# The switched-attention layer of a fused block: its weights are split inside its own pipeline, TensorE's small products stand in five groups, and the row peak is negated where it is taken

## The chip, the cores and the metric

The kernel runs on one core of one Trainium2 chip. The metric is the device time of one execution in microseconds (us). The engines are named as the profile names them: PE is TensorE's matmuls and PEld its loads of the stationary operand, DVE is VectorE, ACT is ScalarE, POOL is GpSimd, SP is the engine whose queue issues the DMAs. Each engine takes its own instructions in order, and they wait for each other by semaphores.

## The reference, cut to what matters

The program is four gated layers of attention and feed-forward on 128 sequences of 64 rows with 128 features. The change lies in the last of the eight stages, a switched attention with 8 heads and 8 experts per head, of which each row takes two:

```python
def _get_sel_gate(x, w, route_scale):
    raw = jnp.einsum('bsd,ed->bse', x, w).reshape(B, S, H, E)
    probs = jax.nn.sigmoid(raw)
    vals, idx = jax.lax.top_k(probs, K)
    vals = vals / jnp.clip(vals.sum(-1, keepdims=True), 1e-09) * route_scale
    return (jax.nn.one_hot(idx, E) * vals[..., None]).sum(-2)
gate_v, gate_o = _get_sel_gate(x, sel_v_w, rs), _get_sel_gate(x, sel_o_w, rs)
q = jnp.einsum('bsd,hpd->bhsp', x, q_w.reshape(H, P, D))
k = jnp.einsum('bsd,hpd->bhsp', x, k_w.reshape(H, P, D))
v = jnp.einsum('bshep,bshe->bhsp', jnp.einsum('bsd,hedp->bshep', x, v_w), gate_v)
att = jax.nn.softmax(jnp.einsum('bhqp,bhkp->bhqk', q, k) * SCALE, axis=-1)
ctx = jnp.einsum('bhqk,bhkp->bqhp', att, v)
out = jnp.einsum('bshep,hepd->bsd', ctx[:, :, :, None, :] * gate_o[..., None], o_w)
...
x = x + jnp.tanh(g_ffn[3]) * _L3_ffn_ref(_layernorm(x), ...)
```

All eight experts of a head are computed and then weighted by the gates, of which six are zero.

## The kernel before, in words

The 8192 rows are 64 tiles of 128 rows (two sequences each). Before the pipeline, `prepare_switch` (a block of its own) loads the weights and makes what the pipeline keeps in SBUF: the product of the query and key weights per head (`sw_pair`), the turned routing weights (`sw_sel`), and for the v and o weights (8 heads x 8 experts each) a high part, rounded to the format that TensorE multiplies in one pass, and a low part, the rest. ACT makes the high part (line 1712), DVE subtracts it (line 1728).

Then `switch_attention` runs the tiles through a software pipeline: `straight` writes, for each turn, every stage for the tile that is `lag` turns behind. So a turn of PE holds the eight v units of one tile, the eight o units of the tile before it, and between them the small products of three tiles. **A unit** (line 2123) is one head: six matmuls of 128x512, three (high x high, high x low, low x high) into bank `ps_sw_a` for experts 4 to 7 and three into `ps_sw_d` for experts 0 to 3; each has two buffers, so unit n needs the buffers of unit n-2 back. ACT weights the four experts of `ps_sw_a` (`sw_scaled`, line 1911), DVE those of `ps_sw_d` in two halves, the mixes (line 2025), and POOL adds the two up (lines 1850 and 1855 for v, 1874 and 1877 for o). The o units of a tile need its context product, which needs all eight v.

The small products of a turn: `turn_x` (line 2131, turns the normalised rows), the turning of the softmax rows in two halves (line 2138), the routing logits (line 2143), `pair_keys` in two halves (line 2152), the scores (line 2176) and the context (line 2165).

DVE's other work stands between the mixes by the table `between`, one entry behind each of the 32 half mixes of a turn: `R[0]` to `R[19]` are the twenty steps of the routing (`R[15]` adds the two largest values per head, 128x16; `R[16]` clips that sum from below, a tensor-scalar op of 128x16; `R[17]` inverts it, `R[18]` and `R[19]` make the gates), `peak` takes the row maximum of the scores, `shifts` turns it into the bias of the exponential, `low_ctx` and `front` belong to the context and to the next normalisation. Half mix h0 and h1 of o unit 2 are called o2h0 and o2h1 below.

Of the kernel before, what the change touches and what calls it, by code (L numbers as in the profile page):

```python
# [1660 lines left out]
RANK = 20  # L1661

def prepare_switch(k, A, C):

    nc = k.nc
    W = {}
    for n in ("v", "o"):
        W[n] = {part: k.sb(f"sw_{n}_{part}", [P, SH, SE, P], F32R) for part in ("high", "low")}  # L1670
    W["pair"] = k.sb("sw_pair", [P, SH, P])
    W["sel"] = k.sb("sw_sel", [P, P])
    W["route"] = k.sb("sw_route", [P, 2, SH])
    with k.scope():
        raw = k.sb("swp_raw", [P, 2, SH, P])
        sel = k.sb("swp_sel", [P, P])
        staged = k.sb("swp_staged", [P, 3, 2, SE, P])
        rs = k.sb("swp_rs", [P, 1])
        ps = [k.psum(f"swp_pair{n}", [P, 4, P]) for n in range(2)]
        ps_sel = k.psum("swp_sel", [P, P])  # L1680
        q = k.sems("swp", "small", "pair_ps", "sel_ps", "kept", "high", "low")
        weights_in = [k.sem(f"swp_weights_in{n}") for n in range(SH)]
        with nc.Block() as block:
            @block.sync
            def _(sp):
                for n, m in enumerate(("q_w", "k_w")):
                    sp.dma_start(raw[:, n], A[f"L3_ffn_{m}"].rearrange("(h p) d -> p h d", p=P)).then_inc(q["small"], 16)
                for n, m in enumerate(("sel_v_w", "sel_o_w")):
                    sp.dma_start(sel[n * S:(n + 1) * S], A[f"L3_ffn_{m}"]).then_inc(q["small"], 16)
                sp.dma_start(rs[:], on_all(A["L3_ffn_route_scale"], 1)).then_inc(q["small"], 16)  # L1690
                for h in range(SH):
                    if h >= 3:
                        sp.wait_ge(q["low"], 2 * (h - 2))
                    for m, n in enumerate(("v", "o")):
                        src = A[f"L3_ffn_{n}_w"][h * SE:(h + 1) * SE].rearrange("e i o -> i e o")
                        sp.dma_start(staged[:, h % 3, m], src).then_inc(weights_in[h], 16)

            @block.tensor
            def _(pe):
                pe.wait_ge(q["small"], 80)  # L1700
                for h in range(SH):
                    m = pe.matmul(ps[h // 4][:, h % 4], raw[:, 1, h], raw[:, 0, h], start=True, stop=True)
                m.then_inc(q["pair_ps"], 1)
                pe.transpose(ps_sel, sel[:], C["ident"][:]).then_inc(q["sel_ps"], 1)

            @block.scalar
            def _(act):
                act.preload_act_table(ACT.Exp)
                for h in range(SH):
                    act.wait_ge(weights_in[h], 32)  # L1710
                    for m, n in enumerate(("v", "o")):
                        act.activation(W[n]["high"][:, h], staged[:, h % 3, m], ACT.Copy).then_inc(q["high"], 1)

            @block.vector
            def _(dve):
                dve.wait_ge(q["pair_ps"], 1)
                for n in range(2):
                    dve.tensor_copy(W["pair"][:, 4 * n:4 * n + 4], ps[n]).then_inc(q["kept"], 1)
                dve.wait_ge(q["sel_ps"], 1)
                dve.tensor_copy(W["sel"][:], ps_sel).then_inc(q["kept"], 1)  # L1720
                ones = C["ones"][:, 0:SH]
                dve.tensor_scalar(W["route"][:, 0], ones, rs[:], None, ALU.mult).then_inc(q["kept"], 1)
                dve.tensor_scalar(W["route"][:, 1], ones, rs[:], C["gates"][:, 7:8], ALU.mult, ALU.mult)\
                    .then_inc(q["kept"], 1)
                for h in range(SH):
                    for m, n in enumerate(("v", "o")):
                        dve.wait_ge(q["high"], 2 * h + m + 1)
                        dve.tensor_tensor(W[n]["low"][:, h], staged[:, h % 3, m], W[n]["high"][:, h].bitcast(F32),
                                          ALU.subtract)\
                            .then_inc(q["low"], 1)  # L1730
    return W
# [502 lines left out]
```

## Time and profile before

| | |
|---|---|
| median of 3 runs | 3305.38 us (3305.01 to 3305.64) |
| the profiled execution | 3302.39 us, its span 3300.6 us |
| PE busy | 2948.8 us, 89% of the span |
| DVE busy | 2788.3 us, 84% |
| ACT busy | 2349.0 us, 71% |
| POOL busy | 2311.0 us, 70% |
| preparation block of the last stage | 1331.6 to 1372.0 us of the span |
| its pipeline of 64 tiles | 1372.0 us to the end |

Times of the trace count from the start of the span. A busy share is an average over stages with different limits, so the stage of the change is looked at by itself. PE's matmuls overlap in the trace: what one costs is the distance to the next one's start, not its length.

### The profile page before, as it was taken

To read this page: it belongs to the slowest core of one execution; us is meant where nothing else is said; L and a number is where in the kernel's file an instruction comes from. 1 tells how busy PE (TensorE), PEld (TensorE's weight loads), DVE (VectorE), ACT (ScalarE), POOL (GpSimd) and SP (SyncE) were. 2 spreads that over 40 slices of the span, in tenths; PEclk is the share of its full clock that TensorE was granted. 3 is DMA by queue.
4 is the path that set the end of the run, shared out by engine and by line. 5 is a ranking of instruction groups with operands and counts; after the bars stand their busy time and mean duration, and the time that the engine had idled before them with its cause. 6 is when DMAs were issued, how large, how long until landed. Compare 5 with 4: busy or idle time off the path is not lost.

```text
span 3300.6 us, 78474 instructions
## 1 busy us (share of the span) xinstructions
PE 2948.8 (89%) x24593; PEld 2204.8 (67%) x24606; DVE 2788.3 (84%) x9096; ACT 2349.0 (71%) x7533; POOL 2311.0 (70%) x3108
## 2 busy tenths in 40 slices
PE   5639997289668999499999999999999999999998
PEld 5526775167345777377777777777777777777776
DVE  4369997599898998588989889898989899898987
ACT  2275665777796666477777777777777777777776
POOL 1179997565696665167777777777777777777777
PEclk9999998599678999699999999999999999999999
DMA  3000000022000110400000000000000000000000
GB/s 103 22 9 18 16 17 7 16 76 73 1 1 19 31 31 26 125 7 9 7 9 8 8 7 9 9 8 8 8 8 9 8 7 9 9 8 7 9 8 5
DMA packets 132957, 63.71 MB, mean 19 GB/s; under 512 B 20416, under 2 KB 132160, under 8 KB 132544
## 3 DMA queue, kind: packets, MB, share of 16 engines
q1 hardware_dynamic: 132544, 58.70, 6.4%
q8 instruction: 199, 3.26, 0.4%
q14 instruction: 214, 1.75, 0.2%
HBM read 41.82 MB, written 8.45 MB: 15 GB/s over the span
## 4 chain that ended last, share of the span: by engine, by line
PE 57%; POOL 0%; DVE 0%; ACT 0%; issue 0%; DMA 0%; POOLq 0%; SPq 0%; DVEq 0%; ACTq 0%
PE ps_sw_a L2123 23%; PE ps_sw_d L2123 22%; PE ps_sw_w L2165 4%; PE ps_sw_w L2152 3%; PE ps_sw_s L2138 2%; PE ps_sw_s L2176 2%; PE ps_sw_m L2143 1%; PE ps_sw_m L2131 0%; ACT sw_scaled L1911 0%; DVE sw_v_part L2025 0%; POOL sw_o_rest L1874 0%; POOL sw_o_rest L1877 0%; DMA sw_x<-scratch_x 0%; POOL sw_o_rest L1870 0%; POOL sw_o_pair L1886 0%
## 5 line engine op out<-in xcount | busy, mean ns | idle before, releaser
L1911 ACT ACTIVATE sw_scaled<-ps_sw_a,sw_gate_o 128x128 f32<-128x128 f32 x2048 | 621.6, 446 | 251.6 <-PE ps_sw_a L2123 244.0
L1911 ACT ACTIVATE sw_scaled<-ps_sw_a,sw_gate_v 128x128 f32<-128x128 f32 x2048 | 598.9, 450 | 200.6 <-PE ps_sw_a L2123 200.5
L2025 DVE SCALAR_TENSOR_TENSOR sw_o_part<-ps_sw_d,sw_gate_o,sw_o_part 128x128 f32<-128x128 f32 x1920 | 555.7, 340 | 60.5 <-PE ps_sw_d L2123 59.5
L1850 POOL TENSOR_TENSOR sw_v_pair<-sw_v_part,sw_scaled 128x256 f32<-128x256 f32 x512 | 379.4, 741 | 153.9 <-DVE sw_v_part L2025 88.2
L2025 DVE SCALAR_TENSOR_TENSOR sw_v_part<-ps_sw_d,sw_gate_v,sw_scaled 128x128 f32<-128x128 f32 x1024 | 305.0, 339 | 128.2 <-PE ps_sw_d L2123 108.4
L1874 POOL TENSOR_TENSOR sw_o_rest<-sw_o_rest,sw_scaled 128x256 f32<-128x256 f32 x384 | 285.6, 744 | 155.1 <-ACT sw_scaled L1911 117.8
L2025 DVE SCALAR_TENSOR_TENSOR sw_v_part<-ps_sw_d,sw_gate_v,sw_v_part 128x128 f32<-128x128 f32 x1024 | 305.6, 340 | 0.0
L1877 POOL TENSOR_TENSOR sw_o_rest<-sw_o_rest,sw_scaled 128x256 f32<-128x256 f32 x384 | 283.4, 738 | 30.1
L1855 POOL TENSOR_TENSOR sw_v<-sw_v_pair 128x128 f32<-128x128 f32 x512 | 244.0, 477 | 40.1
L981 POOL TENSOR_TENSOR at_key_wide<-at_keyT,c_half_heads 128x1024 f32<-128x1024 f32 x128 | 242.7, 1896 | 4.3 <-ACT at_keyT L1078 4.3
L2123 PE MATMUL ps_sw_a<-sw_v_high,sw_xT_high 128*128 128x512 f32 x512 | 236.4, 462 | 0.1
L2123 PE MATMUL ps_sw_a<-sw_o_high,sw_ctx_high 128*128 128x512 f32 x512 | 214.6, 419 | 0.6 <-ACT sw_scaled L1911 0.6
L2123 PE MATMUL ps_sw_d<-sw_o_high,sw_ctx_high 128*128 128x512 f32 x512 | 207.6, 406 | 0.0
L2123 PE MATMUL ps_sw_d<-sw_v_high,sw_xT_high 128*128 128x512 f32 x512 | 206.9, 404 | 0.0
L2123 PE MATMUL ps_sw_a<-sw_v_low,sw_xT_high 128*128 128x512 f32 x512 | 202.7, 396 | 0.0
L2123 PE MATMUL ps_sw_a<-sw_v_high,sw_xT_low 128*128 128x512 f32 x512 | 202.7, 396 | 0.0
L2123 PE MATMUL ps_sw_d<-sw_v_low,sw_xT_high 128*128 128x512 f32 x512 | 202.3, 395 | 0.0
L2123 PE MATMUL ps_sw_a<-sw_o_low,sw_ctx_high 128*128 128x512 f32 x512 | 201.7, 394 | 0.0
L2123 PE MATMUL ps_sw_d<-sw_v_high,sw_xT_low 128*128 128x512 f32 x512 | 201.6, 394 | 0.0
L2123 PE MATMUL ps_sw_d<-sw_o_low,sw_ctx_high 128*128 128x512 f32 x512 | 201.3, 393 | 0.0
L2123 PE MATMUL ps_sw_d<-sw_o_high,sw_ctx_low 128*128 128x512 f32 x512 | 200.3, 391 | 0.0
L2123 PE MATMUL ps_sw_a<-sw_o_high,sw_ctx_low 128*128 128x512 f32 x512 | 200.2, 391 | 0.0
(324 smaller groups left out, 8582.0 us busy)
## 6 DMA issues: line engine op xcount, KB each, us to landing
at_ctxT<-ctx_T SPq DMA_DIRECT2D x128, 64.0 KB, 1.8
re_values<-in_ctx SPq DMA_DIRECT2D x128, 64.0 KB, 2.4
x<-in_x SPq DMA_DIRECT2D x16, 256.0 KB, 3.5
l_ctx<-in_ctx SPq DMA_DIRECT2D x16, 256.0 KB, 2.9
re_ctx<-in_ctx SPq DMA_DIRECT2D x16, 256.0 KB, 3.2
scratch_x<-x SPq DMA_DIRECT2D x64, 64.0 KB, 1.8
swp_staged<-in_L_ffn_v_w SPq DMA_DIRECT2D x8, 512.0 KB, 5.6
swp_staged<-in_L_ffn_o_w SPq DMA_DIRECT2D x8, 512.0 KB, 7.0
```

The lines of the kernel that those rows point to most:

```text
L981: pool.tensor_tensor(key_wide[:, s], keyT[:, s].unsqueeze(1).broadcast_to([P, HALF, P]), C["half_heads"][:].unsqueeze(2).broadcast_to([P, ...
L1850: pool.tensor_tensor(v_pair[:, h % 2], v_part[:, h], scaled[:, h % 4, 2:4], ALU.add)\
L1855: pool.tensor_tensor(v[:, h], v_pair[:, h % 2, 0], v_pair[:, h % 2, 1], ALU.add).then_inc(q["v"], 1)
L1874: pool.tensor_tensor(o_rest[:, 0:2], o_rest[:, 0:2], scaled[:, h % 4, 0:2], ALU.add)\
L1877: pool.tensor_tensor(o_rest[:, 2:4], o_rest[:, 2:4], scaled[:, h % 4, 2:4], ALU.add)\
L1911: act.activation(scaled[:, h % 4, e], ps_a[h % 2][:, e], ACT.Copy, scale=gates[:, s, h, HALF_E + e:HALF_E + e + 1]).then_inc(a_scaled[kind ...
L2025: dve.scalar_tensor_tensor(out=acc[:, e % 2], in0=ps_d[h % 2][:, e], scalar=gates[:, s, h, e:e + 1], in1=before, op0=ALU.mult, op1=ALU.add ...
L2123: m = pe.matmul(bank, lhs[a], w[b][:, h, experts], start=c == 0, stop=c == 2)
L2138: m = pe.matmul(ps_s[t, h], probs[t, s, h], C["ident"][t, t], start=True, stop=True)
L2152: m = pe.matmul(ps_w[n][:, h * P:(h + 1) * P], W["pair"][:, 4 * n + h], xT[:, s], start=True, stop=True)
L2165: m = pe.matmul(ps_w[b][:, h * S:(h + 1) * S], v[t, h], probs_T[t, h], start=True, stop=True)
L2176: m = pe.matmul(ps_s[t], xT[:, s, t], uT[:, :, t], start=True, stop=True)
```

## The change

1. `prepare_switch` is gone. The same weights are loaded, rounded and subtracted inside the pipeline's block. The key and routing products come first; the v weights follow in eight pieces at the end of turn 1 (ACT `round_v`, DVE `low_v`), behind the first tile's scores and exponentials; the o weights in sixteen half pieces between the v units of turns 2 and 3 (`round_o`, `low_o`). Buffers that the pipeline does not use yet hold the raw weights.
2. PE's small products: the two halves of the softmax rows' turning stand together behind `turn_x`, the logits together with the first half of `pair_keys`. Five groups stand between units where there were six.
3. The factor of the softmax is multiplied into `sw_pair`; `peak` writes the negated maximum directly, and the `shifts` op goes.
4. The table `between`: `R[0]` to `R[10]` stand one slot later, `R[11]` moves to the o units, and `R[15]`, `R[16]` move from ahead of `peak` to the slot that `shifts` leaves.

```diff
-def prepare_switch(k, A, C):
...
+        raw_pair = scaled[:].rearrange("p (m a) e d -> p m (a e) d", m=2)
+        raw_sel = y[:, 0]
+        raw_v = [v_part[:, 0:4].rearrange("p h b d -> p (h b) d"), v_part[:, 4:8].rearrange("p h b d -> p (h b) d"), v[:],
...
+        raw_o = [o_part[:].rearrange("p a b d -> p (a b) d"), o_pair[:].rearrange("p a b d -> p (a b) d"), o_rest[:],
+                 spare[:]]
...
+                def fetch_v():
+                    sp.wait_ge(prep["pair_ps"], 1)
+                    for h in range(SH):
+                        if h >= 5:
+                            sp.wait_ge(low["v"], h - 4)
+                        src = A["L3_ffn_v_w"][h * SE:(h + 1) * SE].rearrange("e i o -> i e o")
+                        sp.dma_start(raw_v[h % 5], src).then_inc(raw_in["v"][h % 5], 16)
...
+                straight([(0, fetch), (1, only_first(fetch_v)), (1, only_first(fetch_o(0, 4))), (2, fetch_residual),
+                          (2, only_first(fetch_o(4, 10))), (3, only_first(fetch_o(10, 16))), (4, store)])
...
+                        if i == 0 and h == 0 and kind == "v":
+                            act.wait_ge(low["v"], SH)
...
-                                       scale=float(P) ** -0.5, accum_out=total[:, s, h:h + 1]).then_inc(q["exp"], 1)
+                                       accum_out=total[:, s, h:h + 1]).then_inc(q["exp"], 1)
...
+                stages = [step for st in stages for step in
+                          ([st, (2, round_o(vs.index(st))), (3, round_o(SH + vs.index(st)))] if st in vs else [st])]
+                straight(stages + [(1, round_v(h)) for h in range(SH)])
...
+                        dve.tensor_scalar(W["pair"][:, 4 * n:4 * n + 4], ps_w[n].rearrange("p (h t) -> p h t", h=4),
+                                          float(P) ** -0.5, None, ALU.mult).then_inc(prep["kept"], 1)
...
+                        dve.tensor_tensor(W["v"]["low"][:, h], raw_v[h % 5], W["v"]["high"][:, h].bitcast(F32), ALU.subtract)\
+                            .then_inc(low["v"], 1)
...
-                    dve.tensor_reduce(top[:], ps_s, AX.X, ALU.max).then_inc(q["top"], 1)
-
-                def shifts(i, s, rd):
-                    dve.wait_ge(q["top"], i + 1)
                     if not first(i, 2):
                         dve.wait_ge(q["exp"], SH * (i - 1))
-                    dve.tensor_scalar(shift[:, s], top[:], -float(P) ** -0.5, None, ALU.mult).then_inc(q["shift"], 1)
+                    dve.tensor_reduce(shift[:, s], ps_s, AX.X, ALU.max, negate=True).then_inc(q["shift"], 1)
...
-                    "v": [[], [], [(2, sums(0))], [(2, sums(1))], [(2, sums(2))], [], *R[0:5], R[5] + R[6], R[7],
-                          R[8] + R[9], R[10], R[11]],
-                    "o": [R[12], R[13] + R[14], R[15] + R[16], [(1, peak)], [(1, shifts)], R[17], R[18],
+                    "v": [[], [], [(2, sums(0))], [(2, sums(1))], [(2, sums(2))], [], [], *R[0:5], R[5] + R[6], R[7],
+                          R[8] + R[9], R[10]],
+                    "o": [R[11], R[12], R[13] + R[14], [(1, peak)], R[15] + R[16], R[17], R[18],
...
-                stages = vs[:2] + [(1, turn_x), turns[0], vs[2], turns[1], (1, logits), vs[3], vs[4], (1, pair_keys(0))]
-                stages += [vs[5], (1, pair_keys(1)), vs[6], vs[7], os[0], (1, scores), os[1], (2, context)]
+                stages = vs[:2] + [(1, turn_x)] + turns + vs[2:4] + [(1, logits), (1, pair_keys(0)), vs[4], vs[5]]
+                stages += [(1, pair_keys(1)), vs[6], vs[7], os[0], (1, scores), os[1], (2, context)]
```

On DVE, in every turn of the pipeline, this stood around `peak` (line 2077); each row of line 2025 is one half mix, and the rows from the first one here are o1h0, o1h1, o2h0, o2h1:

```order
L2025 SCALAR_TENSOR_TENSOR sw_o_part<-ps_sw_d,sw_gate_o,sw_o_part 128x128 x2
L2050 TENSOR_TENSOR sw_m_sum<-sw_m_m 128x16
L2051 TENSOR_SCALAR sw_m_clip<-sw_m_sum 128x16
L2025 SCALAR_TENSOR_TENSOR sw_o_part<-ps_sw_d,sw_gate_o,sw_o_part 128x128 x2
L2077 TENSOR_REDUCE sw_top<-ps_sw_s 128x8
L2025 SCALAR_TENSOR_TENSOR sw_o_part<-ps_sw_d,sw_gate_o,sw_o_part 128x128 x2
L2083 TENSOR_SCALAR sw_shift<-sw_top 128x8
L2025 SCALAR_TENSOR_TENSOR sw_o_part<-ps_sw_d,sw_gate_o,sw_o_part 128x128 x2
```

And this stands there in the changed kernel, from o1h0 on (its lines are numbered anew: 2048 are the mixes, 2105 the peak):

```order
L2048 SCALAR_TENSOR_TENSOR sw_o_part<-ps_sw_d,sw_gate_o,sw_o_part 128x128 x2
L2071 TENSOR_TENSOR sw_r_sel<-sw_r_sel 128x128
L2072 TENSOR_TENSOR sw_chosen<-sw_r_p,sw_r_sel 128x128
L2048 SCALAR_TENSOR_TENSOR sw_o_part<-ps_sw_d,sw_gate_o,sw_o_part 128x128 x2
L2105 TENSOR_REDUCE sw_shift<-ps_sw_s 128x8
L2048 SCALAR_TENSOR_TENSOR sw_o_part<-ps_sw_d,sw_gate_o,sw_o_part 128x128 x2
L2073 TENSOR_TENSOR sw_m_sum<-sw_m_m 128x16
L2074 TENSOR_SCALAR sw_m_clip<-sw_m_sum 128x16
L2048 SCALAR_TENSOR_TENSOR sw_o_part<-ps_sw_d,sw_gate_o,sw_o_part 128x128 x2
```

So the sum and the clip of the routing moved from between o1h0 and o1h1 to between o2h0 and o2h1.

On PE, behind the second v unit of every turn, this stood before (the softmax rows' turning is line 2138, the logits are line 2143; the six unit matmuls between them are v unit 2):

```order
L2131 MATMUL ps_sw_m<-c_ident,sw_xhat 128x128
L2138 MATMUL ps_sw_s<-c_ident,sw_probs 64x64 x8
L2123 MATMUL ps_sw_a<-sw_v_high,sw_xT_high 128x512
L2123 MATMUL ps_sw_a<-sw_v_low,sw_xT_high 128x512
L2123 MATMUL ps_sw_a<-sw_v_high,sw_xT_low 128x512
L2123 MATMUL ps_sw_d<-sw_v_high,sw_xT_high 128x512
L2123 MATMUL ps_sw_d<-sw_v_low,sw_xT_high 128x512
L2123 MATMUL ps_sw_d<-sw_v_high,sw_xT_low 128x512
L2138 MATMUL ps_sw_s<-c_ident,sw_probs 64x64 x8
L2143 MATMUL ps_sw_m<-sw_sel,sw_xT 128x128
```

The changed kernel has in the same place the turning in one piece, with the logits two units later (the rows of v units 2 and 3 stand between these two pieces):

```order
L2156 MATMUL ps_sw_m<-c_ident,sw_xhat 128x128
L2163 MATMUL ps_sw_s<-c_ident,sw_probs 64x64 x16
L2148 MATMUL ps_sw_a<-sw_v_high,sw_xT_high 128x512
```

```order
L2170 MATMUL ps_sw_m<-sw_sel,sw_xT 128x128
L2181 MATMUL ps_sw_w<-sw_xT,sw_pair 128x128 x4
L2148 MATMUL ps_sw_a<-sw_v_high,sw_xT_high 128x512
```

One group of small products between units is gone per turn: the second half of the turning no longer stands by itself behind unit 2.

## Rows read from the trace of the kernel before

**Rows 1.** Busy time by stretch: PE, PEld, DVE, ACT, POOL, clock, DMA, GB/s.

```profile
1331.00:1372.00 41.00, 4.00 (x17) 3.60 (x17) 20.60 (x21) 17.32 (x17) 0.00 (x0) 0.50 0.91 232
...
2000.00:2300.00 300.00, 300.00 (x1842) 227.74 (x1842) 270.37 (x962) 228.89 (x896) 229.40 (x355) 1.00 0.03 8
```

**Rows 2.** Line 244, once per tile, in 1600:3200: lengths (ns), first, last start.

```profile
L244 DVE TENSOR_SCALAR sw_xhat<-sw_x,sw_mv,sw_rstd x54: 519/805/816, 1617.3 to 3193.7; 128x128 f32<-128x128 f32 x54
```

**Rows 3.** Timeline of preparation and first tile: start, length, engine, line, work.

```profile
1339.05 3.79 PE L1702 MATMUL ps_swp_pair<-swp_raw 128*128 128x128 f32 x16 [10.41 <-DMA swp_rs<-in_L_ffn_route_scale]
...
1376.64 0.48 PE L2131 MATMUL ps_sw_m<-c_ident,sw_xhat 128*128 128x128 f32 x1 [33.59 <-DVE sw_xhat L244]
...
1387.82 2.22 ACT L1911 ACTIVATE sw_scaled<-ps_sw_a,sw_gate_v 128x128 f32<-128x128 f32 x8
...
1402.72 0.27 DVE L2046 TENSOR_REDUCE sw_m_w<-sw_r_w 128x16 f32<-128x128 f32 x1
```

**Rows 4.** The tile swp_staged: lengths (ns, min/median/max), first and last start, landing.

```profile
L1712 ACT ACTIVATE sw_v_high<-swp_staged x8: 1056/1057/1058, 1342.5 to 1367.8; 128x1024 fp32r<-128x1024 f32 x8
...
L1728 DVE TENSOR_TENSOR sw_v_low<-swp_staged,sw_v_high x8: 1222/1226/1226, 1344.6 to 1368.9; 128x1024 fp32r<-128x1024 f32 x8
...
DMA to landing us min/median/max: 4.6/6.4/7.4
```

**Rows 5.** Timeline of PE around the second half of the turning.

```profile
2423.43 0.39 PE L2123 MATMUL ps_sw_d<-sw_v_low,sw_xT_high 128*128 128x512 f32 x1
2423.66 0.39 PE L2123 MATMUL ps_sw_d<-sw_v_high,sw_xT_low 128*128 128x512 f32 x1
2423.98 0.68 PE L2138 MATMUL ps_sw_s<-c_ident,sw_probs 64*64 64x64 f32 x16
...
2424.83 0.48 PE L2123 MATMUL ps_sw_a<-sw_v_high,sw_xT_high 128*128 128x512 f32 x1
2425.15 0.39 PE L2123 MATMUL ps_sw_a<-sw_v_low,sw_xT_high 128*128 128x512 f32 x1
```

**Rows 6.** Timeline of DVE among the o units of a tile.

```profile
2409.49 0.17 DVE L2051 TENSOR_SCALAR sw_m_clip<-sw_m_sum 128x16 f32<-128x16 f32 x1
...
2411.64 0.61 DVE L2025 SCALAR_TENSOR_TENSOR sw_o_part<-ps_sw_d,sw_gate_o,sw_o_part 128x128 f32<-128x128 f32 x2 [0.86 <-PE ps_sw_d L2123]
2412.16 0.16 DVE L2083 TENSOR_SCALAR sw_shift<-sw_top 128x8 f32<-128x8 f32 x1
2412.23 0.61 DVE L2025 SCALAR_TENSOR_TENSOR sw_o_part<-ps_sw_d,sw_gate_o,sw_o_part 128x128 f32<-128x128 f32 x2
...
2413.54 0.24 DVE L2053 TENSOR_TENSOR sw_norm<-sw_m_inv,sw_route 128x16 f32<-128x16 f32 x1
...
2416.04 0.37 DVE L2055 TENSOR_TENSOR sw_gate_v<-sw_chosen,sw_norm 128x64 f32<-128x64 f32 x1
```

**Rows 7.** Timeline of POOL over the same stretch.

```profile
2412.17 0.76 POOL L1874 TENSOR_TENSOR sw_o_rest<-sw_o_rest,sw_scaled 128x256 f32<-128x256 f32 x1 [1.87 <-ACT sw_scaled L1911]
...
2413.89 0.74 POOL L1874 TENSOR_TENSOR sw_o_rest<-sw_o_rest,sw_scaled 128x256 f32<-128x256 f32 x1
...
2416.41 0.75 POOL L1877 TENSOR_TENSOR sw_o_rest<-sw_o_rest,sw_scaled 128x256 f32<-128x256 f32 x1
```

**Rows 8.** Line 814, an earlier stage: lengths (ns, min/median/max), first and last start.

```profile
L814 DVE TENSOR_SCALAR ff_out_scale<-ff_scale,w_ff_out x16: 196/662/681, 575.0 to 633.4; 128x4 f32<-128x4 f32 x16
```

**Rows 9.** Timelines of DVE and of POOL around line 793, an earlier stage.

```profile
224.21 0.94 DVE L793 TENSOR_SCALAR ff_scale<-ff_amax 128x4 f32<-128x4 f32 x1
...
223.87 1.26 POOL L756 TENSOR_TENSOR ff_y<-ff_y,w_ff_scale 128x512 f32<-128x512 f32 x1 [0.48 <-ACT ff_y L842]
```

**Rows 10.** Timeline of PEld at the end of the o units.

```profile
2419.26 0.19 PEld L2123 LDWEIGHTS ps_sw_d<-sw_v_high,sw_xT_high 128*128 128x128 f32 x1 [0.22 <-DVE sw_o_part L2025]
...
2420.07 0.19 PEld L2123 LDWEIGHTS ps_sw_a<-sw_v_high,sw_xT_high 128*128 128x128 f32 x1 [0.28 <-ACT sw_scaled L1911]
```

**Rows 11.** Waits in 1600:3200: who for whom, total us, times, longest.

```profile
PEld ps_sw_w L2165 <- POOL sw_v L1855: 19.7, 54, 0.6
```

More of the change, by code:

```diff
@@ L1660 @@
 HALF_E = SE // 2
-RANK = 20
-def prepare_switch(k, A, C):
[L1667 to L1731, printed above, removed]
@@ L1734, in unit_before @@
+RANK, ROUTED = 20, 18
 def unit_before(kind, t, h, back):
@@ L1753, in switch_attention @@
     nc = k.nc
-    W = prepare_switch(k, A, C)
+    W = {}
     with k.scope():
+        for n in ("v", "o"):
+            W[n] = {part: k.sb(f"sw_{n}_{part}", [P, SH, SE, P], F32R) for part in ("high", "low")}
+        W["pair"] = k.sb("sw_pair", [P, SH, P])
+        W["sel"] = k.sb("sw_sel", [P, P])
+        W["route"] = k.sb("sw_route", [P, 2, SH])
+        route_scale = k.sb("sw_route_scale", [P, 1])
+        spare = k.sb("sw_spare", [P, HALF_E, P])
         L = ln_buffers(k, "sw")
@@ L1806, in switch_attention, with o_half, only_first, at @@
         stored = [k.sem(f"sw_stored{n}") for n in range(2)]
+        raw_pair = scaled[:].rearrange("p (m a) e d -> p m (a e) d", m=2)
+        raw_sel = y[:, 0]
+        raw_v = [v_part[:, 0:4].rearrange("p h b d -> p (h b) d"), v_part[:, 4:8].rearrange("p h b d -> p (h b) d"), v[:],
+                 scaled[:, 0:2].rearrange("p a e d -> p (a e) d"), scaled[:, 2:4].rearrange("p a e d -> p (a e) d")]
+        raw_o = [o_part[:].rearrange("p a b d -> p (a b) d"), o_pair[:].rearrange("p a b d -> p (a b) d"), o_rest[:],
+                 spare[:]]
+        prep = k.sems("sw_prep", "keys", "small", "pair_ps", "sel_ps", "kept", "route")
+        raw_in = {n: [k.sem(f"sw_raw_in_{n}{h}") for h in range(len(raw))] for n, raw in (("v", raw_v), ("o", raw_o))}
+        high = {n: k.sem("sw_high_" + n) for n in "vo"}
+        low = {n: k.sem("sw_low_" + n) for n in "vo"}
+        def o_half(w, p):
+            return w[:, p // 2, p % 2 * HALF_E:(p % 2 + 1) * HALF_E]
+        def only_first(step):
+            def at(i, s, rd):
+                if i == 0:
+                    step()
+            return at
         with nc.Block() as block:
@@ L1864, in step @@
                         if h == 1:
-                            if not first(i, 1):
+                            if i == 0:
+                                pool.wait_ge(low["o"], 2 * SH)
+                            else:
                                 pool.wait_ge(q["o_paired"], 2 * i)
@@ L1973, in _, with keep_pairs, low_v, step @@
                 dve.wait_ge(q["place"], 16)
+                dve.wait_ge(prep["small"], 48)
+                ones = C["ones"][:, 0:SH]
+                dve.tensor_scalar(W["route"][:, 0], ones, route_scale[:], None, ALU.mult).then_inc(prep["route"], 1)
+                dve.tensor_scalar(W["route"][:, 1], ones, route_scale[:], C["gates"][:, 7:8], ALU.mult, ALU.mult)\
+                    .then_inc(prep["route"], 1)
+                dve.wait_ge(prep["sel_ps"], 1)
+                dve.tensor_copy(W["sel"][:], ps_m[:, 1]).then_inc(prep["kept"], 1)
+                def keep_pairs():
+                    dve.wait_ge(prep["pair_ps"], 1)
+                    for n in range(2):
+                        dve.tensor_scalar(W["pair"][:, 4 * n:4 * n + 4], ps_w[n].rearrange("p (h t) -> p h t", h=4),
+                                          float(P) ** -0.5, None, ALU.mult).then_inc(prep["kept"], 1)
+                def low_v(h):
+                    def step():
+                        dve.wait_ge(high["v"], h + 1)
+                        dve.tensor_tensor(W["v"]["low"][:, h], raw_v[h % 5], W["v"]["high"][:, h].bitcast(F32), ALU.subtract)\
+                            .then_inc(low["v"], 1)
+                    return only_first(step)
+                def low_o(p):
+                    def step():
+                        dve.wait_ge(high["o"], p + 1)
+                        dve.tensor_tensor(o_half(W["o"]["low"], p), raw_o[p % 4], o_half(W["o"]["high"], p).bitcast(F32),
+                                          ALU.subtract).then_inc(low["o"], 1)
+                    return only_first(step)
                 def wide(ap):
@@ L2099, in _ @@
                         stages += [mixes[kind, n // 2][n % 2], *side]
+                        if kind == "v" and n % 2:
+                            stages += [(2, low_o(n // 2)), (3, low_o(SH + n // 2))]
+                stages += [(1, low_v(h)) for h in range(SH)]
                 straight(stages)
@@ L2146, in step @@
                     def step(i, s, rd):
-                        if not first(i, 2):
+                        if i == 0:
+                            pe.wait_ge(prep["kept"], 2 + n)
+                        elif not first(i, 2):
                             pe.wait_ge(q["ctx_low"], 2 * (i - 2) + n + 1)
-                        elif i == 1:
+                        else:
                             pe.wait_ge(q["uT"], 1 + n)
```

50 lines of the change are left out of this document (41 added, 9 removed).

## The prediction

> **What bounds the kernel now.** I read the busy times by stretch first, then the timelines of single engines in the two stretches that the change touches, then who waits for whom. In the pipeline PE is busy for all of 300 us out of 300 at the full clock, DVE for 270 [rows 1]. So a tile's time is PE's, and DVE, with 90%, is the engine that can take its place. Line 244 runs once per tile: (3193.7 - 1617.3) / 53 = 29.74 us per tile [rows 2]. The preparation is another matter: in its 41 us PE works 4 us, DVE 21 and ACT 17, and the DMA engines are busy 91% of the time at 232 GB/s [rows 1]. It is a load with nothing beside it.
>
> That PE is busy all the time does not mean that it never waits: near the end of each tile's o units its weight loads are released by DVE (0.22 us idle before the load for v unit 0's second bank) and by ACT (0.28 us before v unit 1) [rows 10]. In between, DVE and ACT work off what piled up behind the context product. Here the change moves things on DVE.
>
> **The change, part by part: the preparation.** Before, the first scaling of a v unit is at 1387.82 [rows 3]. Now: the key products end as before, at 1339.05 + 3.79 = 1342.8; the routing weights are turned ahead of them, another 0.5. Then the first tile's small chain runs as it did: from its `turn_x` at 1376.64 to the last exponential, behind which the scaling at 1387.82 stands, 11.2 us [rows 3]. So the exponentials end near 1354.5. Beside that the first five v pieces load (2.6 MB at 232 GB/s [rows 1] is 11.3 us from 1343.3 on). Only then do ACT and DVE split the v weights: 1.06 + 1.22 us to the first low part [rows 4], 1356.8. The eighth piece's load waits for the third low part, 2 x 1.22 us on, at 1359.2; landing takes 4.6 to 7.4 us, rounding and subtracting 2.3 us more [rows 4]: 1366.1 to 1368.9. I take 1367: the v units run 21 us earlier.
>
> Part of it is given back. The sixteen half pieces of o cost DVE 1.22 / 2 = 0.61 us each [rows 4], eight in each of two turns, 4.9 us a turn. They have two SBUF inputs, so they will wait for POOL at times (below): 0.3 us each, between nothing and the 0.74 us of a POOL op [rows 7]; 7.3 us a turn. In turn 2 DVE sets the pace (from 1387.82 to 1402.72 for eight v units, [rows 3]) and little hides the addition: 6.5 us. In turn 3 DVE has some waits for PE to fill: 3.5 us. On ACT the same pieces are 0.53 us each, beside DVE's. In SP's queue the next x tile and residual stand behind o loads that wait for low parts, but they are needed only half a turn, some 15 us, later: nothing. The scaling of `sw_pair` takes the place of the copy that was there, before the scores need it: nothing. Sum: -21 + 10 = **-11 us**, between -21 (all hidden) and -5.
>
> **TensorE's groups.** Unit matmuls follow each other in 0.23 us (2423.43 to 2423.66); going into the second half of the turning takes 0.32, coming back out of the small group 0.32 (2424.83 to 2425.15) [rows 5]. Each crossing costs 0.09 us, and one crossing in and one out go away: **-0.18 us a tile**, if PE stays the bound.
>
> **The peak and the table.** The negation is part of the same reduction, nothing by itself. The op that goes (`shifts`) took DVE only 2412.23 - 2412.16 = 0.07 us of its queue [rows 6]. In its slot now stand the sum and the clip, so the question is what they cost there. At o2h0 DVE waits for PE (0.86 us [rows 6]) and ACT starts on the same unit, so o2h0's end and POOL's next addition come together each time: the slot begins at 2412.16, POOL's op of 0.76 us at 2412.17 [rows 6, 7]. The sum starts where `shifts` did and should get in first, as that did. It takes about 0.2 us; the clip must wait for its result and so comes inside POOL's op.
>
> What happens to a small tensor-scalar op on DVE inside a POOL op is not shown at this place, but elsewhere. Line 793, four elements a partition, started 0.34 us into a POOL op that ended at 225.13, and ended itself at 225.15, after 0.94 us [rows 9]. Line 814 has a median of 0.66 us against a least of 0.20 [rows 8]. So the op waits until POOL's is over. The clip took 0.17 us in its old place [rows 6]; in the new one it ends with POOL's op, near 2412.96. The Trainium skill (GPSIMD Engine Reference, Specifications) says that POOL's SBUF interfaces are shared with VectorE, with contention for instructions in a 2-port mode or with two SBUF inputs; by it the clip and the routing products are held, while the mixes, which read one operand from PSUM, are not. This trace agrees (0.94 us in the row above); the rule speaks against the new slot, and the sum by it is the one worked out here from the rows.
>
> A mix starts 0.08 us before such an op's recorded end, so o2h1 comes at 2412.88, 0.65 us late. The next op of two SBUF inputs (`sw_norm`), 0.65 us on from 2413.54, is at 2414.19, inside POOL's op from 2413.89 to 2414.63 [rows 6, 7]; before it ended at 2413.78, now near 2414.67: 0.89 late. `sw_gate_v`, at 2416.04 + 0.89 = 2416.93, falls into POOL's 2416.41 to 2417.16 and ends near 2417.24 where it ended at 2416.41: 0.83 late. POOL's ops keep their times, as they follow ACT. What is behind on DVE are the mixes of o3 to o6, and PE waits for these: the load at 2419.26 moves by 0.83 to 2420.09 [rows 6, 7, 10]. Three unit matmuls of 0.23 us later comes the load for v unit 1, near 2420.85 instead of 2420.07; ACT's wait there vanishes. **+0.78 us a tile.** The bounds: nothing, if the clip gets in ahead of POOL; 0.9, if nothing is caught up.
>
> **Sum.** 0.78 - 0.18 = +0.60 us a tile, for about 60 tiles in the steady pattern: +36 us. With the preparation: +25 us. The profiled execution took 3302.39 us, 1.8 more than its span and 3.0 less than the median of the runs; on the median it is 3305.4 + 25 = **3330 us**.
>
> **Rivals.** (B) *DVE's slot is free.* The clip is not held, or its delay is absorbed: `sw_gate_v` ended right behind a POOL op already (2416.41 is where the next begins [rows 6, 7]), so a delay below some 0.25 us would vanish in that wait. Then only the crossings count, 60 x -0.18 = -11, with -11 from the preparation: 3283 us. It decides at the clip: if it lasts under 0.25 us there, this case holds. For it speaks that `shifts`, also tensor-scalar, was never held there; against it that it was first, and that the clip follows 0.2 us later.
> (C) *The context waits too.* PE already waits for POOL's last v when it comes to the context (54 of 54 times [rows 11]). `R[0]` to `R[10]` stand one slot later, and the reciprocal behind PE's v unit 4 instead of ahead of it; if two of the routing products meet POOL's ops, each 0.3 us, the last v comes some 0.4 us later: 3330 + 60 x 0.4 = 3354.
> (D) *The split is not hidden at all*: the two turns stretch by the whole 21 us; with the +36 that is 3341, with B's -11 it is 3294.
>
> **Chances.** My forecast 0.56 (own range 3313 to 3345, from the preparation's bounds and from 0.45 to 0.8 us a tile; D's upper time lies in it), C 0.14, B 0.25, cancelling near nothing 0.05. The range from B's 3283 to 3350 leaves out most of C and the far end of B. A run of this kernel can be told from no change beyond about 0.2% (6.6 us): faster 0.25, same 0.05, slower 0.70.
>
> **What would show it.** In the new profile line 2074 (the clip) should last about 0.5 us or more, line 2076 (`sw_norm`) 0.4 or more, and PEld should wait for `sw_o_part` about 0.9 us at o unit 6 in each tile; the time per tile at line 244 should be 30.3 us. The first scaling should be near 1367 us. PE should show no crossing of 0.32 us behind v unit 2. I am wrong if the clip is short, or if PE's loads at the end of the o units follow without a gap; wrong in the preparation if the low parts of v end after 1372.

## The result, and the profile after

The changed kernel takes 3319.7 us (median of 6 runs, 3316.4 to 3323.7) where before takes 3305.1 (6 runs): ratio 1.0046, 95% interval 1.0036 to 1.0055. It is slower by 14.6 us. The profiled execution took 3318.97 us, its span 3316.9.

The first fence is from the profile of after: the head of the chain that ended last, and line 244 as in [rows 2].

```profile
PE 47%; DVE 10%; issue 1%; POOL 0%; ACT 0%; DMA 0%; SPq 0%; POOLq 0%; ACTq 0%; DVEq 0%
...
L244 DVE TENSOR_SCALAR sw_xhat<-sw_x,sw_mv,sw_rstd x53: 791/902/909, 1608.1 to 3179.4; 128x128 f32<-128x128 f32 x53
```

A tile takes (3179.4 - 1608.1) / 52 = 30.22 us, 0.47 more than before. DVE now has 10% of that chain. In the profile of before its share rounds to nothing:

```profile
PE 57%; POOL 0%; DVE 0%; ACT 0%; issue 0%; DMA 0%; POOLq 0%; SPq 0%; DVEq 0%; ACTq 0%
```

Next, the steps that moved to the slot behind the peak, by line over the whole run (lengths in ns, min/median/max), and `sw_gate_v`:

```profile
L2073 DVE TENSOR_TENSOR sw_m_sum<-sw_m_m x64: 164/166/176, 1351.5 to 3261.3; 128x16 f32<-128x16 f32 x64
L2074 DVE TENSOR_SCALAR sw_m_clip<-sw_m_sum x64: 174/602/609, 1351.7 to 3261.5; 128x16 f32<-128x16 f32 x64
L2076 DVE TENSOR_TENSOR sw_norm<-sw_m_inv,sw_route x64: 165/670/676, 1352.2 to 3263.1; 128x16 f32<-128x16 f32 x64
L2078 DVE TENSOR_TENSOR sw_gate_v<-sw_chosen,sw_norm x64: 208/285/474, 1352.6 to 3265.8; 128x64 f32<-128x64 f32 x64
```

The timelines of DVE and of POOL show why the clip and the norm are long (compare [rows 6] and [rows 7]):

```profile
2414.76 0.61 DVE L2048 SCALAR_TENSOR_TENSOR sw_o_part<-ps_sw_d,sw_gate_o,sw_o_part 128x128 f32<-128x128 f32 x2 [0.86 <-PE ps_sw_d L2148]
2415.28 0.17 DVE L2073 TENSOR_TENSOR sw_m_sum<-sw_m_m 128x16 f32<-128x16 f32 x1
2415.48 0.60 DVE L2074 TENSOR_SCALAR sw_m_clip<-sw_m_sum 128x16 f32<-128x16 f32 x1
2416.00 0.60 DVE L2048 SCALAR_TENSOR_TENSOR sw_o_part<-ps_sw_d,sw_gate_o,sw_o_part 128x128 f32<-128x128 f32 x2
2416.52 0.23 DVE L2075 RECIPROCAL sw_m_inv<-sw_m_clip 128x16 f32<-128x16 f32 x1
2417.11 0.67 DVE L2076 TENSOR_TENSOR sw_norm<-sw_m_inv,sw_route 128x16 f32<-128x16 f32 x1
```

```profile
2415.28 0.77 POOL L1854 TENSOR_TENSOR sw_o_rest<-sw_o_rest,sw_scaled 128x256 f32<-128x256 f32 x1 [1.78 <-ACT sw_scaled L1893]
2416.13 0.73 POOL L1857 TENSOR_TENSOR sw_o_rest<-sw_o_rest,sw_scaled 128x256 f32<-128x256 f32 x1
2417.01 0.74 POOL L1854 TENSOR_TENSOR sw_o_rest<-sw_o_rest,sw_scaled 128x256 f32<-128x256 f32 x1
```

The sum starts with POOL's addition and is short. The clip comes 0.20 us later and ends at 2416.08, with POOL's addition (2416.05). The norm starts 0.10 us into another one and ends at 2417.78, with that (2417.75). From the sum to the next mixes DVE needs 2416.00 - 2415.28 = 0.72 us; in before `shifts` needed 0.07 in that slot.

The old place was not free of such holds. In before the sum stood inside a POOL operation too and lasted until just behind its end:

```profile
2408.89 0.57 DVE L2050 TENSOR_TENSOR sw_m_sum<-sw_m_m 128x16 f32<-128x16 f32 x1
```

```profile
2408.70 0.72 POOL L1867 TENSOR_TENSOR sw_o_rest<-sw_scaled 128x256 f32<-128x256 f32 x1 [0.90 <-issue]
```

But behind the peak DVE had to wait 0.86 us for PE in any case [rows 6], and so that hold cost nothing. In after DVE waits 0.86 us at the same point again (first row above). The clip and the norm are now held behind that wait, where PE waits for DVE (below).

PE's weight loads show who waits (idle time in brackets). The loads for o units 4 to 7 and the next v unit 0:

```profile
2416.65 0.19 PEld L2148 LDWEIGHTS ps_sw_d<-sw_o_high,sw_ctx_high 128*128 128x128 f32 x1 [0.30 <-DVE sw_o_part L2048]
2418.35 0.19 PEld L2148 LDWEIGHTS ps_sw_d<-sw_o_high,sw_ctx_high 128*128 128x128 f32 x1 [0.48 <-DVE sw_o_part L2048]
2420.17 0.19 PEld L2148 LDWEIGHTS ps_sw_d<-sw_o_high,sw_ctx_high 128*128 128x128 f32 x1 [0.61 <-DVE sw_o_part L2048]
2421.55 0.19 PEld L2148 LDWEIGHTS ps_sw_d<-sw_o_high,sw_ctx_high 128*128 128x128 f32 x1 [0.15 <-DVE sw_o_part L2048]
2423.18 0.19 PEld L2148 LDWEIGHTS ps_sw_d<-sw_v_high,sw_xT_high 128*128 128x128 f32 x1 [0.40 <-DVE sw_o_part L2048]
```

And PEld's waits in 1600:3200 (who for whom, total us, times, longest):

```profile
PEld ps_sw_d L2148 <- DVE sw_o_part L2048: 100.1, 250, 0.6
...
PEld ps_sw_d L2148 <- DVE sw_v_part L2048: 21.6, 53, 0.5
...
PEld ps_sw_w L2194 <- POOL sw_v L1833: 19.1, 53, 0.4
```

In before the first of these was:

```profile
PEld ps_sw_d L2123 <- DVE sw_o_part L2025: 35.6, 162, 0.3
```

The wait for `sw_o_part` is 1.9 us a tile, where before had 0.66. A new one has come, 0.4 us a tile, for the mixes of v unit 6 at o unit 0's second bank; the wait at the context is as before [rows 11].

### The profile page after: what moved, and what is told of

It is laid out like the page before. It is cut to its first block, busy times and chain, and to the rows that moved or that the text cites. A ratio compares the mean times of both kernels' runs of the same rounds, so it can differ in the third digit from the quotient of the medians.

```text
span 3316.9 us, 78425 instructions
## 1 busy us (share of the span) xinstructions
PE 2965.4 (89%) x24593; PEld 2204.6 (66%) x24606; DVE 2792.4 (84%) x9040; ACT 2342.1 (71%) x7540; POOL 2324.5 (70%) x3108
## 4 chain that ended last, share of the span: by engine, by line
PE 47%; DVE 10%; issue 1%; POOL 0%; ACT 0%; DMA 0%; SPq 0%; POOLq 0%; ACTq 0%; DVEq 0%
PE ps_sw_d L2148 18%; PE ps_sw_a L2148 17%; DVE sw_o_part L2048 5%; PE ps_sw_w L2194 4%; PE ps_sw_w L2181 3%; PE ps_sw_s L2163 2%; PE ps_sw_s L2205 2%; DVE sw_ctx_low L2097 1%; DVE sw_m_clip L2074 1%; DVE sw_norm L2076 1%; DVE sw_m_inv L2075 0%; PE ps_sw_m L2170 0%; DVE sw_v_part L2048 0%; PE ps_sw_m L2156 0%; ACT sw_scaled L1893 0%
## 5 line engine op out<-in xcount | busy, mean ns | idle before, releaser
L1893 ACT ACTIVATE sw_scaled<-ps_sw_a,sw_gate_o 128x128 f32<-128x128 f32 x2048 | 613.0, 431 | 266.9 <-PE ps_sw_a L2148 260.6
L2048 DVE SCALAR_TENSOR_TENSOR sw_v_part<-ps_sw_d,sw_gate_v,sw_v_part 128x128 f32<-128x128 f32 x1024 | 297.7, 330 | 0.0
L2148 PE MATMUL ps_sw_d<-sw_o_high,sw_ctx_high 128*128 128x512 f32 x512 | 227.9, 445 | 14.5 <-DVE sw_o_part L2048 10.4
L2148 PE MATMUL ps_sw_a<-sw_v_high,sw_xT_high 128*128 128x512 f32 x512 | 220.5, 431 | 7.6 <-DVE sw_v_low L1987 7.6
```

Of the source, the lines that this page charges most:

```text
L1893: act.activation(scaled[:, h % 4, e], ps_a[h % 2][:, e], ACT.Copy, scale=gates[:, s, h, HALF_E + e:HALF_E + e + 1]).then_inc(a_scaled[kind ...
L2048: dve.scalar_tensor_tensor(out=acc[:, e % 2], in0=ps_d[h % 2][:, e], scalar=gates[:, s, h, e:e + 1], in1=before, op0=ALU.mult, op1=ALU.add ...
L2148: m = pe.matmul(bank, lhs[a], w[b][:, h, experts], start=c == 0, stop=c == 2)
```

## The experiments

All are made from one of the two kernels, and each was run in five rounds beside before, whose median then lay between 3305.1 and 3307.5 us; the ratios are to that. "Per tile" comes from line 244, as above. The v half runs from the first matmul of v unit 0 to that of o unit 0, the o half from there to the next v unit 0 (worked out from PE's timeline, typical values over some 55 tiles).

| kernel | us | ratio to before, 95% interval | per tile | v half | o half |
|---|---|---|---|---|---|
| before | 3305.1 | | 29.74 | 15.15 | 14.59 |
| after | 3319.7 | 1.0046 (1.0036 to 1.0055) | 30.22 | 14.65 | 15.57 |
| table_back | 3271.4 | 0.9901 (0.9887 to 0.9914) | 29.40 | 14.68 | 14.72 |
| clip_back | 3278.5 | 0.9918 (0.9905 to 0.9932) | 29.51 | 14.68 | 14.82 |
| v_slots_back | 3309.6 | 1.0014 (1.0005 to 1.0023) | 30.03 | 14.66 | 15.37 |
| no_pool_o2 | 3273.6 | 0.9908 (0.9894 to 0.9921) | 29.51 | 14.69 | 14.82 |
| groups_alone | 3286.5 | 0.9942 (0.9929 to 0.9954) | 29.42 | 14.82 | 14.59 |
| weights_alone | 3286.5 | 0.9940 (0.9928 to 0.9953) | 29.63 | 15.02 | 14.61 |
| table_alone | 3350.2 | 1.0137 (1.0123 to 1.0151) | 30.48 | 15.15 | 15.33 |
| two_step_peak | 3274.7 | 0.9902 (0.9886 to 0.9919) | 29.46 | 14.70 | 14.75 |
| gate_early | 3275.5 | 0.9912 (0.9899 to 0.9926) | 29.44 | 14.69 | 14.76 |
| exps_early | 3274.1 | 0.9899 (0.9884 to 0.9914) | 29.42 | 14.40 | 15.02 |
| routes_spread | 3232.0 | 0.9778 (0.9764 to 0.9791) | 28.79 | 14.42 | 14.38 |

### Is it the table?

**table_back**: after, with the table of before and the shifts' slot empty.

```diff
-"v": [..., [], [], *R[0:5], R[5] + R[6], R[7], R[8] + R[9], R[10]],
-"o": [R[11], R[12], R[13] + R[14], [(1, peak)], R[15] + R[16], R[17], R[18],
+"v": [..., [], *R[0:5], R[5] + R[6], R[7], R[8] + R[9], R[10], R[11]],
+"o": [R[12], R[13] + R[14], R[15] + R[16], [(1, peak)], [], R[17], R[18],
```

> The changed kernel with VectorE's table of before (v sides from the sixth slot, sum and clip at o slot 2), the shifts' slot left empty; the five groups, the negated peak and the split inside the block stay. Theory H (the changed table alone makes the tile longer: clip and norm are held by GpSimd's operation among the o units, and the v sides one slot later make o unit 0 wait for v unit 6's mixes): the o half falls from 15.57 to 14.5 us, the v half from 14.64 to 14.4, the period from 30.22 to about 28.9 to 29.1, the time from 3320 to 3240 to 3255 us. Rival R (VectorE's table matters little, since the work is the same in sum; TensorE's groups or the wider loads of weights set the period): period 30.0 or more, time 3308 or more.

48 us faster than after and 1% faster than before: the table is the whole loss, and theory R falls. H's size was wrong by 16 us: the v half does not change (14.68, expected 14.4), since the wait behind the later v sides is in the o half, and the o half stays at 14.72 (expected 14.5). What is left of PE's waits for DVE:

```profile
PEld ps_sw_d L2148 <- DVE sw_o_part L2048: 34.9, 165, 0.3
...
PEld ps_sw_d L2148 <- DVE sw_v_part L2048: 1.4, 4, 0.6
```

**clip_back** and **v_slots_back** undo one half of the table each (first and second diff). In clip_back `R[11]` to `R[14]` also move, by one slot at most.

```diff
+"o": [R[11] + R[12], R[13] + R[14], R[15] + R[16], [(1, peak)], [], R[17], R[18],
```

```diff
+"v": [..., [], *R[0:5], R[5] + R[6], R[7], R[8] + R[9], R[10], R[11]],
+"o": [R[12], R[13] + R[14], [], [(1, peak)], R[15] + R[16], R[17], R[18],
```

> The changed kernel with sum and clip back at o slot 2, R11 and R12 sharing o slot 0, R13 and R14 in slot 1; the v sides stay one slot later. Theory H: the o half loses the 0.98 us that it gained, clip near 0.17 and norm near 0.24 us, the wait of o unit 0 for the v part stays at about 0.4 us; period 29.1 to 29.3, time 3255 to 3265 us. Rival R: period 30.0 or more, 3308 or more.

> The changed kernel with the v sides back at the sixth slot, sum and clip kept behind the peak. Theory H: the clip stays near 0.60 us, the wait of o unit 0 for the v part goes (0.40 us in the row, some 0.26 of it in TensorE's starts), period 29.9 to 30.0, time 3302 to 3308 us. A rival in which the v slots are the whole loss: period 29.2, time about 3260.

Moving sum and clip back takes 0.71 us off a tile (0.63 where the v sides are back too, v_slots_back against table_back), moving the v sides back 0.19 (0.11 where the clip is back too). Both have the sign that was expected; clip_back ended 14 us above its range, v_slots_back 2 us above. In clip_back o unit 0 still waits for `sw_v_part` (22.1 us, 54 times), and in v_slots_back `sw_o_part` is still waited for (101.3 us, 253 times): two separate causes. As in before, the sum is held in clip_back's old slot (a median of 0.51 us), and the clip behind it takes 0.17.

### Is it GpSimd beside it?

**no_pool_o2**: after, without GpSimd's two additions for o unit 2, so that four experts of that unit, 4 to 7, are missing from the sum (each addition carries two; the expectation below says two in all).

```diff
-                        if h == 0:
+                        if h in (0, 2):
                             return
```

> The changed kernel with GpSimd's two additions for o unit 2 left out (so two experts of the second half of that unit are missing from the sum); VectorE's table as changed. Theory H (clip and norm are long because GpSimd is at work beside them): clip 0.17 and norm 0.24 us again, the period shorter by 0.43 + 0.43, about 29.4, time 3265 to 3275 us. Rival S (the place in VectorE's row costs, whatever GpSimd does): clip and norm keep 0.6 us or the o units are late all the same, time 3310 or more.

DVE's row is that of after, instruction by instruction, and its timeline now reads:

```profile
2424.33 0.16 DVE L2073 TENSOR_TENSOR sw_m_sum<-sw_m_m 128x16 f32<-128x16 f32 x1
2424.52 0.17 DVE L2074 TENSOR_SCALAR sw_m_clip<-sw_m_sum 128x16 f32<-128x16 f32 x1
2425.13 0.24 DVE L2075 RECIPROCAL sw_m_inv<-sw_m_clip 128x16 f32<-128x16 f32 x1
2425.72 0.16 DVE L2076 TENSOR_TENSOR sw_norm<-sw_m_inv,sw_route 128x16 f32<-128x16 f32 x1
```

The clip and the norm are short in the new slots, and a tile takes 29.51 us, just what clip_back takes. So the place costs nothing; GpSimd at work beside it costs 0.71 us. Rival S falls. PE waits for `sw_o_part` only 1.0 us in all (4 times, clip_back 34.2 us), which makes the tile no shorter than clip_back's.

### The parts one at a time

**groups_alone** is before with PE's five groups and ACT's order.

```diff
-stages = vs[:2] + [(1, turn_x), turns[0], vs[2], turns[1], (1, logits), vs[3], vs[4], (1, pair_keys(0))]
-stages += [vs[5], (1, pair_keys(1)), vs[6], vs[7], os[0], (1, scores), os[1], (2, context)]
+stages = vs[:2] + [(1, turn_x)] + turns + vs[2:4] + [(1, logits), (1, pair_keys(0)), vs[4], vs[5]]
+stages += [(1, pair_keys(1)), vs[6], vs[7], os[0], (1, scores), os[1], (2, context)]
```

> The kernel of before with TensorE's five groups per tile and ScalarE's order that goes with them, nothing else. Theory G (the groups gave the 0.34 us per tile by which the changed kernel with its old table is ahead of before, 0.07 of it the shift that is gone): the v half falls from 15.15 to 14.7, the period from 29.74 to 29.4 to 29.5, the time from 3305 to 3285 to 3289 us. Rival of the forecast (a crossing less is worth 0.18 us per tile): period 29.55, 3294 us. Rival N (the negated peak or the weights gave it): 3303 or more.

Theory G holds: 0.33 us a tile, 20 us, though the v half falls to 14.82 only, not to 14.7. The turning in PE's timeline, against [rows 5]:

```profile
2412.18 1.15 PE L2138 MATMUL ps_sw_s<-c_ident,sw_probs 64*64 64x64 f32 x32
2413.26 0.50 PE L2123 MATMUL ps_sw_a<-sw_v_high,sw_xT_high 128*128 128x512 f32 x1
```

From the first small product to the next unit it is 1.08 us. In before the two halves took 0.61 us each from their first small product to what follows (means over the tiles), 1.22 together. So joining them saves 0.14 us beside the two crossings of 0.09 us, and the logits 0.02: 0.09 + 0.09 + 0.14 + 0.02 = 0.34.

**weights_alone** is before with the split inside the block, the scale in the pair weights, and the two-step peak kept. As a diff against table_back, in which `peak` also writes `top` again and ACT's order goes back to that of before:

```diff
+dve.tensor_scalar(shift[:, s], top[:], -1.0, None, ALU.mult).then_inc(q["shift"], 1)
-stages = vs[:2] + [(1, turn_x)] + turns + vs[2:4] + [(1, logits), (1, pair_keys(0)), vs[4], vs[5]]
+stages = vs[:2] + [(1, turn_x), turns[0], vs[2], turns[1], (1, logits), vs[3], vs[4], (1, pair_keys(0))]
```

> The kernel of before with the weights split inside the block (and the scale folded into the pair weights), but its two-step peak, its table and its orders on TensorE and ScalarE. Theory: the period stays at 29.7, the first v unit comes some 21 us sooner, about half of it is given back in the next turns, time lower by 11 to 13 us, 3292 to 3294. Rival (the split on ScalarE and VectorE is not hidden in the first turns): 3300 or more; rival (nothing is given back): 3284.

20 us faster, 6 us below the range of the theory and 2 above the rival in which nothing is given back. That rival is not the cause: o unit 0 of the first tile comes 17.1 us sooner than in before, the v unit 0 behind it 14.4, so a part is given back. The rest comes from the steady tiles, which take 0.12 us less (29.63). PE waits less there for `sw_o_part` (22.5 us, 108 times, where before has 35.6 us, 162 times). Why a steady tile whose instructions stand in the same order is shorter, these runs do not tell.

**table_alone** is before with the changed table, the shift kept ahead of the sum.

```diff
+"v": [..., [], [], *R[0:5], R[5] + R[6], R[7], R[8] + R[9], R[10]],
+"o": [R[11], R[12], R[13] + R[14], [(1, peak)], [(1, shifts)] + R[15] + R[16], R[17], R[18],
```

> The kernel of before with the changed table alone: v sides one slot later, R11 among the o sides, sum and clip behind the shift at o slot 4. Theory H: sum and clip come behind the shift into GpSimd's operation and are held until it ends; o half from 14.59 to 15.4 to 15.7, period up by 0.8 to 1.0, time 3353 to 3365 us. Rival (the loss comes only together with the new groups): within 10 us of before.

44 us slower, 0.74 us a tile; a little below the range, but far from the rival. Its timeline of DVE shows that it is not the clip as such that is held:

```profile
2412.86 0.16 DVE L2083 TENSOR_SCALAR sw_shift<-sw_top 128x8 f32<-128x8 f32 x1
2412.93 0.72 DVE L2050 TENSOR_TENSOR sw_m_sum<-sw_m_m 128x16 f32<-128x16 f32 x1
2413.68 0.17 DVE L2051 TENSOR_SCALAR sw_m_clip<-sw_m_sum 128x16 f32<-128x16 f32 x1
```

POOL's addition begins at 2412.86 and takes 0.76 us. Here the shift gets in beside it, the sum is held to its end, and the clip behind it is short.

**two_step_peak** is table_back with the two-step peak: the groups and the weights together, without the negation.

> The changed kernel with the table of before and also the two-step peak of before (maximum, then the shift in the next o slot): groups and split weights alone together. Theory A (groups and weights add up, and the negated peak is what keeps their sum from 39 to 34 us): o half 14.6 instead of 14.72, time 3265 to 3268 us. Rival B (the negated peak takes 0.07 us of VectorE's starts away per tile and helps): 3274 to 3278. Rival C (the peak makes no difference; the two gains overlap): 3270 to 3273.

Its ratio to before is that of table_back within the intervals: the negated peak makes no difference that these runs can tell. Theory A falls. The 3274.7 us lies in B's range, but before took 2 us more beside it than beside table_back (3307.5 and 3305.3), so B and C stay undecided. The two gains of 20 us each do not add up: 33 are left.

### What is waited for once DVE is relieved

PE's 0.65 us a tile of waiting for `sw_o_part` in table_back (34.9 us in 54 tiles) led to three more kernels, each made from the one before it.

**gate_early**: inverse, norm and `gate_v` directly behind the peak, where DVE and POOL both wait for PE.

```diff
-"o": [R[12], R[13] + R[14], R[15] + R[16], [(1, peak)], [], R[17], R[18], ... R[19] + [(0, front(1))],
+"o": [R[12], R[13] + R[14], R[15] + R[16], [(1, peak)] + R[17] + R[18] + R[19], [], [], [], ... [(0, front(1))],
```

> The changed kernel with the table of before, and R17, R18 and R19 (inverse, norm, gate_v) directly behind the peak, where VectorE and GpSimd both wait for the context group. Theory H: VectorE's row from o unit 2 on sets the end of the o half; it loses 0.16 + 0.32 + 0.29 us of starts there, TensorE's waits for o_part (0.65 us per tile in that kernel) shrink to 0.1 to 0.3, o half 14.2 to 14.4, time 3235 to 3255 us. Rival A (ScalarE's scaling takes over as the thing waited for, at o unit 7 and v unit 1): gain under 0.15 us per tile, 3262 or more. On the other side: the three lie before o unit 2 and make it late, 3275 or more.

The theory falls: no gain. The waits for `sw_o_part` are gone from the list, but PE waits for ACT's scaling all the more (in table_back 15.0 us, 55 times):

```profile
PEld ps_sw_a L2148 <- ACT sw_scaled L1893: 20.5, 66, 0.3
```

ACT has no idle time from o unit 2's scaling on until v unit 1 is scaled, with the exponentials between. Rival A holds. The other rival gives nearly the same time, but o unit 2 is not late: DVE still waits 0.39 us for PE there (0.97 in table_back).

**exps_early**: the peak one slot sooner, and two pairs of exponentials in ACT's idle time ahead of o unit 2.

```diff
-... os[:3] + [(2, keep_ctx(0)), os[3], exps[0]]
-stages += [os[4], (2, keep_ctx(1)), os[5], exps[1], os[6], exps[2], os[7], exps[3]]
+... os[:2] + exps[:2] + [os[2], (2, keep_ctx(0)), os[3]]
+stages += [os[4], (2, keep_ctx(1)), os[5], os[6], exps[2], os[7], exps[3]]
-"o": [..., R[15] + R[16], [(1, peak)] + R[17] + R[18] + R[19],
+"o": [..., [(1, peak)], R[15] + R[16] + R[17] + R[18] + R[19],
```

> The kernel with the early gate, the peak one o slot sooner (behind o unit 1's first mixes), sum to gate_v behind the next mixes, and the first two pairs of exponentials before o unit 2's scaling, in ScalarE's idle time there (2.54 us in the row). Theory (in the early-gate kernel ScalarE's row from o unit 2 on sets the end of the o half): ScalarE loses 1.16 us there, TensorE's waits at v unit 0 and 1 (0.24 and 0.11 us) go, the o half falls from 14.76 to 14.3 to 14.5, time 3248 to 3262 us. Rival (the exponentials come too late for the gap and delay o unit 2's scaling and the context's copy): 3280 or more. Rival (TensorE itself is the limit): 3271 to 3276.

No gain again, though ACT's wait is gone from the list. The time is the one that I gave for a PE at its limit, but the reason is another: PE now waits for DVE at o unit 0.

```profile
PEld ps_sw_d L2148 <- DVE sw_v_part L2048: 32.9, 54, 0.8
```

The v half fell by 0.29 us, and DVE, whose routing products are held there by POOL in turn (R9, 128x128 from two SBUF tiles, took 0.81 us, as it did in before), cannot follow.

**routes_spread**: some of these steps one slot later, the peak one sooner.

```diff
-"v": [..., *R[0:5], R[5] + R[6], R[7], R[8] + R[9], R[10], R[11]],
-"o": [R[12], R[13] + R[14], [(1, peak)], R[15] + ... + R[19],
+"v": [..., *R[0:7], R[7] + R[8], R[9], R[10]],
+"o": [R[11], [(1, peak)], R[12] + R[13] + R[14], R[15] + ... + R[19],
```

> The kernel with the early exponentials, whose wait is now at o unit 0's second bank (0.61 us for v unit 6's mixes), with VectorE's route steps spread: R5 and R6 in slots of their own, R7 with R8, R9, R10; R11 behind o unit 0's first mixes, the peak one slot sooner, R12 to R14 behind o unit 1's first mixes. Theory (that wait is VectorE's lateness over the last v units alone, and neither TensorE nor ScalarE is at its limit): the wait shrinks to 0.2 us or less, period 29.42 to 28.9 to 29.1, time 3242 to 3258 us. Rival (the wait moves again, to the context's v or to ScalarE's scaling): period 29.3 or more, 3266 or more.

Now the time falls, to 2.2% below before. PE's waits for other engines are nearly gone; what is left is "issue", mostly behind the groups of small products:

```profile
PEld ps_sw_a L2148 <- issue: 44.6, 55, 0.8
...
PEld ps_sw_d L2148 <- DVE sw_o_part L2048: 1.2, 5, 0.4
```

The tile takes 28.79 us, below the range, and the time is 10 us below it too. It is the fastest kernel of the table and the only one more than 2% ahead of before. Its three steps were only run on top of each other, so whether it needs all of them is not shown.

## Why the prediction was right, and where its sizes were off

**Preparation, -11 us: the sum right, half of the give-back in another place.** The first scaling of a v unit is at 1366.72, forecast 1367, so the 21 us are there. o unit 0 of the first tile starts at 1406.85 against 1422.73 in before (15.9 left, 5.2 given back; forecast 6.5), the next v unit 0 at 1425.07 against 1437.32 (12.3 left, 3.6 given back; forecast 3.5): -12 us. But the second part was not lost among the v units, where the forecast put it: ahead of the second tile's v units, too, 15.9 us were left (1390.24 against 1406.19). It was lost in the o half behind them, which took 18.22 us (14.59 in before; 0.98 of the difference is the table's, below), with PE waiting 1.37 us for `sw_v_part` and 1.38 us for `sw_v`. Alone (weights_alone) it was worth 14 there, and 0.12 us a tile that I had not seen.

**TensorE's groups, -0.18 us a tile: this is the step that was mis-sized.** It counted the two crossings, right at 0.09 us each, and took nothing for the turning itself, which is 0.14 us shorter in one piece. Measured alone: -0.33. The 0.15 us between, 60 times, are 9 us, nearly the 10 by which the forecast of +25 exceeds the +14.6. The terms do not simply add up, however: groups and weights together give 0.34 us a tile (table_back), not 0.33 + 0.12. With the table's 0.82 that makes +0.48 where the forecast had +0.60; 60 x 0.48 - 12 is +17, near the 16.3 us between the two profiled spans and 2 us above the 14.6 of the medians.
**The peak and the table, +0.78: the chain was right, one cost was missing.** POOL's first addition for o unit 2 starts at 2412.17 in before and at 2415.28 in after, 3.11 us later. Counted from it, DVE and PE did what the forecast said:

| step | forecast + 3.11 | in after |
|---|---|---|
| o2h1 starts | 2415.99 | 2416.00 |
| `sw_norm` ends | 2417.78 | 2417.78 |
| `sw_gate_v` ends | 2420.35 | 2420.34 |
| PE's load for v unit 0's second bank | 2423.20 | 2423.18 |

The clip is held to the end of POOL's addition (0.60 us) and the norm behind it (0.67), and no_pool_o2 shows that this is the cause, for 0.71 us. `sw_gate_v` lasts only 0.29 us because it comes late in POOL's addition, as forecast, and ends 0.08 us behind it. Two things came otherwise. PE's wait was not one of 0.9 us at o unit 6 but five pieces from o unit 4 on. And the later v sides, priced at nothing unless the context waits, cost 0.11 to 0.19 us by way of o unit 0's second bank. The changed table costs after 30.22 - 29.40 = 0.82 us a tile, and before 0.74. That 0.78 came so near is in part luck: the hold is worth 0.63 to 0.71 by itself, and the v sides that were missed fill the gap.

**The rivals.** B (the slot is free) needed a clip below 0.25 us; it took 0.60. C (the context waits) did not come: 19.1 us in 53 times as against 19.7 in 54. D (the split is not hidden) did not either: 12 of the 21 us were left. B's 3283 is nonetheless near what the change gives when only the table is left out, 3271. The stated range, 3313 to 3345, is narrower than its two bounds give together (3305.4 - 21 + 60 x 0.45 = 3311 and 3305.4 - 5 + 60 x 0.8 = 3348); 3319.7 lies in both.
